# Layer norms of the next layer made inside the last iteration of the pass before

**Profile.** One profiled execution on the slowest core, in us unless ns is written; L12 is line 12 of the kernel. 1 busy time (PEld: TensorE's weight loads), 2 busy tenths in 40 slices (PEclk: granted clock), 3 DMA queues, 4 the chain that ended last, 5 costly groups with the idle time before them and its releaser, 6 DMA issues.

```text
span 6295.7 us, 87281 instructions
## 1 busy us (share of the span) xinstructions
PE 5271.7 (84%) x24977; PEld 4430.6 (70%) x24977; DVE 3384.1 (54%) x9879; ACT 1311.4 (21%) x2962; POOL 3878.9 (62%) x4349
## 2 busy tenths in 40 slices
PE   0165766499999999989999899999999999987894
PEld 0154655267777777777888787778887788866782
DVE  9866666445555555455446544555455554547223
ACT  0011111011111111133224322331112311111340
POOL 5767777765655555688888883316763167636006
PEclk9976888699999999999999999999999999998995
DMA  1022122233333333611001101223332144453324
GB/s 43 24 79 81 55 63 58 83 104 98 100 99 98 101 98 98 69 46 42 17 16 39 39 17 27 82 65 100 104 100 80 62 114 114 109 95 96 97 89 133
DMA packets 319773, 477.58 MB, mean 76 GB/s; under 512 B 99008, under 2 KB 240054, under 8 KB 319470
## 3 DMA queue, kind: packets, MB, share of 16 engines
q0 software_dynamic: 153136, 262.81, 17.0%
q1 hardware_dynamic: 166334, 211.17, 10.9%
HBM read 371.27 MB, written 102.33 MB: 75 GB/s over the span
## 4 chain that ended last, share of the span: by engine, by line
PE 68%; DMA 10%; POOL 8%; DVE 8%; issue 4%; ACT 1%; DVEq 0%; SPq 0%; ACTq 0%; POOLq 0%
PE bank L2384 18%; PE bank L2395 14%; POOL scratch_sorted L1013 7%; DMA scratch_sorted<-sb_FREE 6%; PE bank L2430 6%; PE bank L2445 6%; PE bank L2612 5%; PE bank L2594 5%; PE bank L2881 3%; PE bank L2737 3%; PE bank L2375 2%; DMA sb_rows<-scratch_xn,sb_row_of 2%; PE bank L2923 1%; DVE sb_STATE L1498 1%; DMA sb_HT<-scratch_ys,sb_srec 1%
## 5 line engine op out<-in xcount | busy, mean ns | idle before, releaser
L1020 POOL DMA_INDIRECT sb_rows<-scratch_xn,sb_row_of x1760 | 1718.4, 976 | 1430.9 <-PE bank L2430 605.5
L1013 POOL DMA_INDIRECT scratch_sorted<-sb_FREE x1564 | 1608.2, 1028 | 486.8 <-issue 330.6
L2395 PE MATMUL bank<-sb_work_FT,sb_W 128*128 128x250 f32 x4400 | 1008.9, 381 | 20.4 <-ACT sb_work_FT L1100 16.0
L1100 ACT ACTIVATE sb_HT<-bank,sb_cols 128x250 f32<-128x250 f32 x1333 | 553.7, 467 | 1979.1 <-PE bank L2594 1060.9
L2395 PEld LDWEIGHTS bank<-sb_work_FT,sb_W 128*128 128x128 f32 x4400 | 846.5, 193 | 135.7 <-ACT sb_work_FT L1100 23.5
L2384 PE MATMUL bank<-sb_W,sb_HT 128*125 128x256 f32 x4000 | 893.4, 380 | 0.7 <-ACT sb_HT L1100 0.7
L2384 PEld LDWEIGHTS bank<-sb_W,sb_HT 128*125 128x125 f32 x4000 | 752.5, 188 | 115.0 <-ACT sb_HT L1100 1.1
L2445 PE MATMUL bank<-sb_rows,sb_work_TM 128*125 128x257 f32 x1760 | 471.4, 392 | 72.7 <-DMA sb_rows<-scratch_xn,sb_row_of 72.2
L1822 DVE TENSOR_TENSOR sb_STATE<-sb_STATE,bank 125x257 f32 x440 | 185.5, 422 | 623.0 <-PE bank L2445 594.1
L1767 DVE TENSOR_TENSOR sb_FREE<-sb_FREE,bank 125x257 f32 x440 | 185.8, 422 | 620.1 <-PE bank L2430 584.8
L2430 PE MATMUL bank<-sb_rows,sb_work_TM 128*125 128x257 f32 x1760 | 440.1, 389 | 34.4 <-DMA sb_rows<-scratch_xn,sb_row_of 25.2
(11 more groups left out here) (392 smaller groups left out, 7008.5 us busy)
## 6 DMA issues: line engine op xcount, KB each, us to landing
sb_rows<-scratch_xn,sb_row_of POOLq DMA_INDIRECT x1760, 2.8
scratch_sorted<-sb_FREE POOLq DMA_INDIRECT x1564, 2.4
scratch_qT<-sb_work_QF SPq DMA_DIRECT2D x100, 250.0 KB
sb_work_QF<-scratch_qT SPq DMA_DIRECT2D x100, 250.0 KB
sb_work_XC<-in_x SPq DMA_DIRECT2D x50, 250.0 KB
sb_work_ZT<-scratch_xn SPq DMA_DIRECT2D x50, 250.0 KB
sb_W<-in_L_mix_W SPq DMA_DIRECT2D x9, 1024.0 KB
sb_work_XC<-scratch_zs SPq DMA_DIRECT2D x28, 256.0 KB, 2.6
```

Of the source, the lines that this page charges most:

```text
L1013: nc.gpsimd.indirect_dma_start(out=sorted_d[e], out_offset=bass.IndirectOffsetOnAxis(ap=pos[e][0:n, c:c + 1], axis=0), in_=rec[e][0:n, 2 * ...
L1020: nc.gpsimd.indirect_dma_start(out=rows[:, t % RING, 0:D], out_offset=None, in_=table, in_offset=bass.IndirectOffsetOnAxis(ap=row_of[:, t: ...
L1100: return nc.scalar.activation(dst, source, func, **k)
L2395: ins = nc.tensor.matmul(dst[:, b, :], w[:, k0 + k, 128 * (b0 + b):128 * (b0 + b) + 128], source[:, k, :], start=(n == 0), stop=(n == 2 * ...
```

**Old kernel.**

| What | Value |
|---|---|
| time, median of 3 | 6301.56 us |
| profiled execution's own time | 6297.91 us |
| its span | 6295.7 us |
| TensorE matmul busy | 5271.7 us (84%) |
| VectorE busy | 3384.1 us (54%) |
| ScalarE busy | 1311.4 us (21%) |
| GpSimd busy | 3878.9 us (62%) |
| GpSimd's wait ahead of the first gather of the second message sum (at 3917.68 us) | 86.86 us |
| a multiply of the norm chain on 2 columns (125x2), on 50 columns (125x50) | 0.16 us, 0.21 us |

**Task.**

```python
def _layernorm(x, g, b):
    mu = x.mean(-1, keepdims=True)
    var = ((x - mu) ** 2).mean(-1, keepdims=True)
    return (x - mu) * jax.lax.rsqrt(var + EPS) * g + b

def _linear_attn(x, Wq, Wk, Wv, Wo, bo):
    q = jax.nn.softmax(split(x @ Wq) * scale, axis=-1)
    k = jax.nn.softmax(split(x @ Wk) * scale, axis=-2)    # over all rows
    v = split(x @ Wv)
    context = jnp.einsum('bhnd,bhne->bhde', k, v)
    out = jnp.einsum('bhnd,bhde->bhne', q, context)
    ...
    return out @ Wo + bo

for i in range(DEPTH):                                     # DEPTH = 4
    h = _layernorm(x, ln1_g[i], ln1_b[i])
    x = x + _linear_attn(h, Wq[i], Wk[i], Wv[i], Wo[i], bo[i])
    h = _layernorm(x, ln2_g[i], ln2_b[i])
    x = x + (jax.nn.gelu(h @ W1[i] + b1[i], approximate=False) @ W2[i] + b2[i])
```

**Change tried.** VectorE makes the inverse deviations of blocks 0 to 47 for layer n + 1, and the normed rows of its blocks 0 to 3, inside the last iteration of B1.n, behind the last group addition and ahead of the wait for the pass's last output. The two memsets go with them. Behind the pass, in A1.n + 1, it makes the inverse deviations of blocks 48 and 49 alone. TensorE and ScalarE run the first stage of A1 (turn and scale of these rows) ahead of `enter`; TensorE enters the phase between the first key products and the first query products. Layer 0 is as before.

```diff
-                    for s in slots_of(j + 1):
-                        if j >= 1:
-                            wait(dve, a1_pe[n].done("ctx", j - 1))
-                        for t in range(2):
-                            b = 4 * (j + 1) + 2 * s + t
-                            ins = nc.vector.tensor_scalar(ZA[(j + 1) % 2][:, s, t, 0:D], XM[:, b, :], MVA[:, b, 0:1],
-                                                          DY[:, b:b + 1], ALU.subtract, ALU.mult)
-                        ins.then_inc(*a1_dve[n].add(f"z.{s}", j + 1))
+                    normed_a1(j, n)
...
+            def norms_of(n, first_block, blocks, ready=lambda: None):
...
+                if first_block == 0:
+                    for x in ZA:
+                        mark(0, nc.vector.memset(x[:, :, :, D:D + 1], 1.0))
+                ready()
+                mark(0, nc.vector.tensor_scalar(DG[:, at], MVA[:, at, 1], EPS, None, ALU.add))
+                rsqrt(DG[:, at], DY[:, at], DT[:, at], GUESS, mark)
...
                 if n:
                     enter(dve, f"A1.{n}")
-                norms_of_all()
-                for j in range(-1, NP + 1):
+                    norms_of(n, 4 * (NP - 1), 2)
+                else:
+                    norms_of(n, 0, NT)
+                    body_a1(-1)
+                for j in range(NP + 1):
                     body_a1(j)
...
                     add_groups_beside(phase, i, 3, 2, 4)
+                    if not after and slots == (0,) and phase != f"B1.{LAYERS - 1}":
+                        norms_of(n + 1, 0, 4 * (NP - 1),
+                                 lambda: (self_wait(phase, "ntake", i - 1), wait(dve, pe_done.done(phase, "out", i - 1))))
+                        normed_a1(-1, n + 1)
                     for s in slots:
                         wait(dve, pe_done.done(phase, "out", i, s))
```

TensorE (ScalarE has the same order, with its `enter` behind `body_a1(-1)`):

```diff
                         hidden(pfeat(PB[s]), wk, 0, ((FT[s], 0),)).then_inc(*a1_pe[n].add(f"k.{s}", j))
+                    if j == 0 and n:
+                        enter(pe, f"A1.{n}")
...
-                begin(f"A1.{n}")
-                for j in range(-1, NP + 1):
+                if not n:
+                    enter(pe, f"A1.{n}")
+                body_a1(-1)
+                pe.wait_ge(weights_loaded[f"A1.{n}"], weight_loads[f"A1.{n}"])
+                for j in range(NP + 1):
                     body_a1(j)
```

More of the change, by code:

```diff
@@ L91 @@
 LEAD = 4
+NORM_STEPS = 28
 PACED = 0
@@ L1229, in body_a1 @@
                         move(QT[s], QT[s], ACT.Exp, scale=SCALE).then_inc(*a1_act[n].add(f"qexp.{s}", j))
-                enter(act, f"A1.{n}")
-                for j in range(-1, NP + 1):
+                if not n:
+                    enter(act, f"A1.{n}")
+                body_a1(-1)
+                if n:
+                    enter(act, f"A1.{n}")
+                for j in range(NP + 1):
                     body_a1(j)
@@ L1965, in _, with mark, normed_a1 @@
             enter(dve, "A1.0")
+            def norms_of(n, first_block, blocks, ready=lambda: None):
+                norm_marks = [(15 + NORM_STEPS * (n - 1) if n else 0) + (15 if first_block else 0)]
+                at = slice(first_block, first_block + blocks)
+                def mark(k, ins):
+                    ins.then_inc(norm_step, 1)
+                    norm_marks[0] += 1
+                    dve.wait_ge(norm_step, norm_marks[0])
+                if first_block == 0:
[4 more added lines that the diff above has]
+                rsqrt(DG[:, at], DY[:, at], DT[:, at], GUESS, mark)
+            def normed_a1(j, n):
+                for s in slots_of(j + 1):
+                    if j >= 1:
+                        wait(dve, a1_pe[n].done("ctx", j - 1))
+                    for t in range(2):
+                        b = 4 * (j + 1) + 2 * s + t
+                        ins = nc.vector.tensor_scalar(ZA[(j + 1) % 2][:, s, t, 0:D], XM[:, b, :], MVA[:, b, 0:1],
+                                                      DY[:, b:b + 1], ALU.subtract, ALU.mult)
+                    ins.then_inc(*a1_dve[n].add(f"z.{s}", j + 1))
             for n in range(LAYERS):
@@ L2077, in begin_b1, with body_b1 @@
                     one_hots_beside(phase, i, 0)
-                def body_b1(i, slots, after, phase=f"B1.{n}", begin=begin_b1):
+                def body_b1(i, slots, after, phase=f"B1.{n}", begin=begin_b1, n=n):
                     if phase in TURNS_FROM and isinstance(i, int) and i == TURNS_FROM[phase]:
```

**Estimate beforehand.** At three passages TensorE waits for VectorE's serial norm chain and first normed rows. Savings of 8.1 + 4.1 + 4.1 = 16.3 us, subtracted from 6301.56 us, gave 6285 us, range 6278 to 6294.

**Outcome.** Change in run time: -0.17%.

The changed kernel took 6294.03 us (median of 20 runs, 6287.03 to 6299.20) against 6304.68 us (median of 20 runs) for the kernel before: 10.65 us less, a ratio of 0.9983 with a 95% interval of 0.9976 to 0.9990. That is faster, by 0.17%: an interval of 6 to 15 us. Timed once more against other runs of the kernel before, the ratio was 0.9982 (0.9973 to 0.9991). The time lies at the upper edge of the predicted range, and about two thirds of the predicted saving of 16.3 us arrived. The prediction subtracted its 16.3 us from 6301.56 us, the median of 3 runs of the kernel before; the median of 20 is 3.1 us higher.

A forecast was written before the change was run, and what follows sets the result against it.

The forecast's parts named there:

- faster by over 0.2%: Whole kernel: the time falls by more than 0.2%, given a chance of 0.74.
- the band that it gave 0.23: Whole kernel: the time stays within 0.2% of the kernel before, given a chance of 0.23.
- the first passage gives 8.1 us: First passage: VectorE reaches the second key maximum at about 3354.6 in place of 3362.76, 8.1 us saved.
- the moved work at the other two is too late: Second and third passage: moved work delays the final add by 3.5 us, leaving 4.1 us saved at each.
- the short chain costs about as much as the long one, 3.34 us: Behind the last add: the norm chain for the last two blocks is hardly shorter, given the old one's 3.34 us.
- the next phase shifts as a whole by what the maxima gain: Phase behind each passage: a chain through all three engines, so all of it moves earlier; 16.3 us in sum.
- nothing behind the passages takes the gain back: Behind the passages: the gathers had 86.86 us of slack ahead of their start and do not take it back.
- The way to slower: All three passages: early rows help nothing, a 3.5 us short chain is paid in series; about 6312 us, slower chance 0.03.

**Why the prediction was right about the sign and too high in size.**

The main cause of the measured gain: at three passages between layers TensorE stood idle while VectorE alone made a chain of 13 dependent small operations and the first normed rows (9.16 us at the first), and the change hides most of this behind work that runs anyway. Between the same matmuls TensorE's idle time fell from 9.2 to 3.7 us, from 14.7 to 9.4 and from 14.4 to 10.2, the three passages became 7.5, 3.2 and 3.2 us shorter, and the whole stretch from the first to behind the third 13.8 us; the kernel became 10.65 us faster (ratio 0.9983, interval 0.9976 to 0.9990). Moving VectorE's work alone is not enough: with TensorE and ScalarE waiting for the phase's begin as before, the ratio was 0.9995 (0.9986 to 1.0004) and the third passage won 0.6 us instead of 4.3 at its second key maximum.

The prediction was 16.3 us, 6285 us in time; the measured gain is 10.65 us. Of the 9.0 us between 6285 and 6294.03, 5.65 are missing gain and 3.1 are the lower time of the kernel before from which it subtracted (6301.56 us by 3 runs, 6304.68 by 20), a matter of luck in the sample; the rest is rounding. What it held most likely, faster by over 0.2% (0.74), did not come: 0.17% lies in the band that it gave 0.23.

- That the first passage gives 8.1 us, as VectorE had 11.32 us of idle time for the moved work: held. From the start of the pass's last products to the operation behind the second key maximum it took 22.43 us (3341.05 to 3363.48) and takes 14.13 us (3340.55 to 3354.68): 8.3 us less. Once ScalarE had loaded its table, 7.5 us of it were left. By the prediction TensorE's side let the second key maximum run at 3353.6 at the earliest; its first key products ended at 3351.13 already, as TensorE, no longer idle for 9.16 us, now ran them at its full granted clock (1.00, where it had been 0.66): turns and key products took 5.4 us instead of 7.2. It did not count this; no harm came of it, as VectorE's short chain ended last.
- That the moved work at the other two is too late, and delays the pass's last add by 3.5 us: held. It was 3.4 us. With the chain alone put ahead of the last group additions the delay was gone (1.63 us from addition to add, 5.09 with the change) and these passages won 6.1 and 6.6 us in place of 3.2 and 3.2; that kernel ran at 0.9977 (0.9967 to 0.9986).
- That the short chain costs about as much as the long one, 3.34 us: roughly. It took 3.3 us in the first passage (3350.08 to 3353.38) and 2.6 in the third (4794.60 to 4797.18). The second key maximum won 4.8 us in the second passage and 4.3 in the third, not 4.1; with the 8.3 of the first that is 17.4 us, slightly more than the predicted sum.
- That the next phase shifts as a whole by what the maxima gain: this step failed. ScalarE's table load of 1.28 us had run in its idle time; by the new order of waits it runs behind the last one, and its exponential comes 1.36 us later behind VectorE's difference. Of the 8.3, 4.8 and 4.3 us at the maxima 7.5, 4.0 and 3.6 were left when the context's products began: 0.8 us lost each time, 2.3 in all. With the load ahead of the wait these products came 1.3, 1.3 and 0.7 us earlier than with the change.
- That nothing behind the passages takes the gain back: this step failed, and it is the larger miss. I had looked at the gathers alone. In the stage behind the last pass the changed kernel took 205.3 and 201.9 us in two traces where the kernel before took 198.4, 198.6 and 198.5 in three (one of them with a memset moved), with TensorE granted the lower level for 30.7 and 23.9 us instead of 17.1. All six other kernels with VectorE's new work took 200.6 to 205.4 us. TensorE's idle time in that stage did not change by more than 1 us in the two traces of the change (43.7 and 43.4 us, 43.0 before), so the loss is matmuls at the lower level. The diff changes nothing in that stage.
- The way to slower, that the early rows help nothing and three short chains are paid in series: it did not come. The maxima came 8.3, 4.8 and 4.3 us earlier.

By the traces, 13.8 us won less 6.8 lost leave 7.0 us, and 12.3 less 3.4 leave 8.9 in the second trace of the change; both lie in the measured interval of 6 to 15. So a part of the predicted gain was given back to slower matmuls in a stage that is the same in both programs. What is open is why the clock is granted less there; no run took it apart, and how much it takes in the executions that were not traced isn't known.

One rival for the missing gain was tested and is small in the change itself: GpSimd's memset of 10.84 us that can hold VectorE's norm chain in pass B1.1. It cost 0 and 1.8 us in two traces of the change and 0 and 3.5 us in two of the kernel before, and moving it away changed neither kernel's time by more than its uncertainty (0.9978 with the change, 0.9998 without). It weighed more in the traces of two variants: with the table load early and the memset where it was, 9.4 and 10.8 us were lost there and the kernels ran at 0.9992 and 0.9989 (the first of these traces is of that kernel's slowest execution); with the memset moved the second of them ran at 0.9979. The intervals of 0.9989 and 0.9979 overlap, so that the memset decided it is likely and not shown.

**What to carry to other kernels.**

Moving a serial chain off a border between phases pays only where the moved work finds idle time ahead of the next wait, and only if the consumers may cross the border too: look for the last wait in the iteration it moves into, and for the phase's wait of every engine downstream. When waits are reordered, look where table loads end up; a load that was free in an idle stretch can come to stand behind the wait that ends it. A wait of TensorE can cost more than its length, as the matmuls behind it may run at the lower clock level. And a gain in one stage shifts all that follows against free-running engines and against the clock, so compare the traces to the end, matmul by matmul, before counting it.

**What the runs showed of the hardware.**

- A memset on GpSimd held a small VectorE operation until it ended. Operations on four columns that take 0.17 us took 1.70, 3.99, 4.00, 9.45 and 11.24 us in five traces, and each ended within 0.03 us of the end of the 10.84 us memset. All were one-input scalar operations between on-chip tiles. Where the memset was moved, a copy between on-chip tiles was held in the same way (two copies took 5.63 us, 0.38 elsewhere). Statistics (BATCH_NORM_STATS2 and AGGREGATE) ran at their usual 1.40 and 0.44 us beside it (3844.85 and 3846.17, the memset from 3845.30). By the Trainium skill, page "SBUF — State Buffer", section "SBUF: two separate sides", VectorE in a two-port mode and GpSimd take one pair of ports as an exclusive lock: whichever starts first has the pair for its whole instruction, and the other is fully blocked. The traces agree in that each held operation ended with the memset; no row shows the mode of an operation, and the one of 11.24 us is recorded from 0.37 us ahead of the memset's start (3831.42 and 3831.79).
- The table load took 1.28 us wherever it stood, and an exponential of one element followed it after 0.01 us.
- TensorE's granted clock fell while it stood idle between passes, and the work behind the gap paid for it: behind the 9.16 us wait, at a granted clock of 0.66, eight turns took 2.08 us and sixteen key products 4.93; without the wait, at 1.00, they took 1.02 and 3.62. Behind a wait of 3.00 us the same key products took 5.80 us at 0.59.
- Stretches at the lower level of TensorE's clock recurred at the same matmuls in all three traces of the old order (17.1 us of them in the last stage each time), and in another, also repeated pattern in four of the kernels with the new order (30.7 us), though nothing in that stage differs between the programs.
